# First two products of the first pass by chunks, and another order in the last channel

**Profiler page.** One profiled execution on the slowest core, in us unless ns is written; L12 is line 12 of the kernel. 1 busy time (PEld: TensorE's weight loads), 2 busy tenths in 40 slices (PEclk: granted clock), 3 DMA queues, 4 the chain that ended last, 5 costly groups with the idle time before them and its releaser, 6 DMA issues.

```text
span 2325.6 us, 41472 instructions
## 1 busy us (share of the span) xinstructions
PE 2298.1 (99%) x12066; PEld 1989.4 (86%) x12067; DVE 1024.5 (44%) x1945; ACT 650.2 (28%) x1001; POOL 664.7 (29%) x585
## 2 busy tenths in 40 slices
PE   8999999999999999999999999999999989999999
PEld 7788888888888888888888888888888879999998
DVE  6754333333332233333321111111211149999998
ACT  3432222122222222221222212212222224444443
POOL 2202111111111111111153150424200027777775
PEclk9999999999999999999999999999999999999999
DMA  5722333333222233333265464555444459999996
GB/s 186 224 73 79 88 87 87 87 92 92 78 78 78 61 90 87 87 87 88 92 191 165 126 186 122 154 158 157 120 121 120 123 165 316 317 317 318 317 317 236
DMA packets 311280, 346.96 MB, mean 149 GB/s; under 512 B 158211, under 2 KB 214596, under 8 KB 311236
## 3 DMA queue, kind: packets, MB, share of 16 engines
q1 hardware_dynamic: 107108, 210.90, 29.5%
q10 hardware_dynamic: 198496, 118.26, 17.5%
q0 software_dynamic: 5632, 17.24, 2.3%
HBM read 225.22 MB, written 121.08 MB: 149 GB/s over the span
## 4 chain that ended last, share of the span: by engine, by line
PE 97%; DMA 1%; DVE 1%; issue 0%; ACT 0%; ACTq 0%; SPq 0%; DVEq 0%; POOL 0%; POOLq 0%
PE pair L1757 12%; PE pair L1759 11%; PE pair L1758 11%; PE pair L1997 10%; PE pair L1944 10%; PE pair L1946 10%; PE pair L1945 10%; PE pair L1804 4%; PE pair L2002 4%; PE pair L1861 3%; PE pair L1773 2%; PE pair L1775 2%; PE pair L1774 2%; PE pair L1988 2%; PE pair L1809 2%; PE pair L1971 1%
## 5 line engine op out<-in xcount | busy, mean ns | idle before, releaser
L1944 PE MATMUL pair<-w,x_hi 128*128 x1040 | 404.7, 389 | 0.8 <-POOLq L881 0.8
L1945 PE MATMUL pair<-w,x_hi 128*128 x1040 | 404.6, 389 | 0.0
L1946 PE MATMUL pair<-w,x_lo 128*128 x1040 | 404.6, 389 | 0.0
L1757 PE MATMUL pair<-x_hi,m_hi 128*128 128x512 f32 x1024 | 404.1, 395 | 0.0
L1759 PE MATMUL pair<-x_hi,m_lo 128*128 128x512 f32 x1024 | 399.4, 390 | 0.0
L1758 PE MATMUL pair<-x_lo,m_hi 128*128 128x512 f32 x1024 | 399.2, 390 | 0.0
L957 ACT ACTIVATE x_out<-pair,b 128x512 f32<-128x512 f32 x128 | 88.2, 689 | 511.0 <-PE pair L1861 511.0
L1944 PEld LDWEIGHTS pair<-w,x_hi 128*128 128x128 f32 x1040 | 195.2, 188 | 41.6 <-issue 1.2
L1647 DVE TENSOR_TENSOR x_lo<-x_raw,x_hi 128x1024 fp32r<-128x1024 f32 x65 | 86.7, 1334 | 325.6 <-ACT x_hi L1050 325.6
L1946 PEld LDWEIGHTS pair<-w,x_lo 128*128 128x128 f32 x1040 | 195.2, 188 | 40.6
L1945 PEld LDWEIGHTS pair<-w,x_hi 128*128 128x128 f32 x1040 | 195.2, 188 | 40.5
(11 more groups left out here) (337 smaller groups left out, 4125.9 us busy)
## 6 DMA issues: line engine op xcount, KB each, us to landing
x_raw<-x_dram SPq DMA_DIRECT2D x132, 256.0 KB, 3.4
x_dram<-x_out ACTq DMA_DIRECT2D x260, 128.0 KB, 3.4
x_raw<-xt_dram SPq DMA_DIRECT2D x64, 512.0 KB, 5.9
x_dram<-x_out ACTq DMA_DIRECT2D x128, 256.0 KB, 2.6
out_dram<-out_sb ACTq DMA_DIRECT2D x64, 512.0 KB, 5.9
x_sb<-x_dram SPq DMA_DIRECT2D x62, 512.0 KB, 7.2
t_raw<-kpad_dram SPq DMA_DIRECT2D x64, 384.0 KB, 4.2
t_raw<-kpad_dram SPq DMA_DIRECT2D x64, 320.0 KB, 6.0
```

The source lines that it names most:

```text
L1757: pe.matmul(out, w_hi, v_hi, start=start, stop=False)
L1944: pe.matmul(out, slot_hi[:, k, :], hi, start=(k == 0), stop=False)
L1945: pe.matmul(out, slot_hi[:, k, :], lo, start=False, stop=False)
L1946: last = pe.matmul(out, slot_lo[:, k, :], hi, start=False, stop=(k == KB - 1))
```

**Starting point.**

| what | value |
|---|---|
| median of three runs | 2326.92 us |
| the profiled execution's own time, and its span | 2327.14 us, 2325.6 us |
| TensorE busy | 2298.1 us, 99% of the span |
| share of TensorE in the chain that ended last | 97% |
| first matmul starts | 8.14 us |
| matmuls of the first product, from start to start, 9.13 to 13.40 us | 0.43 us |
| the same, 14.30 to 19.77 us | 0.23 us |
| off-diagonal matmuls of the last channel (128x256), from start to start | 0.12 us |
| last matmul starts | 2319.68 us |
| ScalarE's copy of the last middle product | 2316.62 us, 0.37 us long |
| a 256 KB store issued from ScalarE's queue, issue to landing | 2.6 us (median) |

**Reference program.**

```python
x = x + x @ W.T + 2 * sum_e gate_e * (x @ A_e.T) @ B_e.T      # layer 0, top 2 of 8 experts
x = x + x @ W1.T + b1 + 2 * (x @ As[slot].T) @ Bs[slot].T     # layer 1, slot by batch
x = x + x @ W2[adapter_by_batch].T                            # layer 2
x = x + mask * (causal_conv(x, K) + D * x)                    # layer 3: 64 channels of 1024 steps, 128 batches
```

**Change tried.** In the first pass the blocks 0 and 1 are no longer made one after the other. One transfer brings the same chunk of both `s` blocks (128 KB), the next the chunk of `a1` (256 KB); ScalarE and VectorE split both, and TensorE does six matmuls, three for each block, per chunk. The chunks with the identity, 0 and 1, come last, and the last two chunks are done block by block. In the last channel TensorE does the off-diagonal square before the two halves, VectorE adds the middle product when the square is done, the second half of the output waits for these additions, and each half of the output is copied and stored by itself. The diff, without the lines that only adapt counters of semaphores:

```diff
--- before.py
+++ after.py
...
         assert nc.sbuf_base - s_start == 6 * s_size
-        s_parts = [[nc.alloc_sbuf_tensor_at(f"s{i}_{part}", [P, KB, P], F32R, offset=s_start + (2 * i + n) * s_size)
-                    for n, part in enumerate(("hi", "lo"))] for i in range(3)]
-        s_raw = [nc.alloc_sbuf_tensor_at(f"s_raw{i}", [P, KB, P], F32, offset=s_start + (2 * i + 1) * s_size)
-                 for i in range(3)]
+        s_all = nc.alloc_sbuf_tensor_at("s_all", [P, 3, 2, KB, P], F32R, offset=s_start)
+        s_all_raw = nc.alloc_sbuf_tensor_at("s_all_raw", [P, 3, 2, KB, P], F32, offset=s_start)
+        s_parts = [[s_all[:, i, part] for part in range(2)] for i in range(3)]
+        s_raw = [s_all_raw[:, i, 1] for i in range(3)]
...
+        pair_order = [*range(2, KB), 0, 1]
+
+        def times_loaded(g):
+
+            return g // 3 + (1 if g % 3 == 2 else 0)
+
         def on_diagonal(r):
...
-                load_s(0)
-                for j in range(KB):
+                for j in pair_order:
+                    sp.dma_start(s_all_raw[:, 0:2, 1, j, :], io["s0"][0:2, :, j, :].rearrange("n p c -> p n c")
+                                 ).then_inc(qa_loaded[j], 16)
                     sp.dma_start(q_raw[0][:, j, :], io["a1"][j]).then_inc(qa_loaded[j], 16)
-                load_s(1)
                 load_s(2)
...
                     if m < KB:
-                        pool.wait_ge(s_loaded[g % 3], 16 * (g // 3 + 1))
+                        if g < 2:
+                            pool.wait_ge(qa_loaded[g], 32)
+                        else:
+                            pool.wait_ge(s_loaded[g % 3], 16 * times_loaded(g))
                         blk = s_raw[g % 3][:, m, :]
...
                                         channel_multiplier=1, compare_op=ALU.is_equal, fill=0.0))
+                small_constants()
                 diag_s(0)
-                small_constants()
                 diag_s(1)
...
                 act.sem_inc(out_stored[1], 16)
-                s_hi(0)
-                for j in range(KB):
-                    act.wait_ge(qa_loaded[j], 16)
+                for j in pair_order:
+                    act.wait_ge(qa_loaded[j], 32)
                     act.copy(q_parts[0][0][:, j, :], q_raw[0][:, j, :]).then_inc(q_hi_ready, 1)
-                s_hi(1)
+                    if j < 2:
+                        act.wait_ge(s_diag, j + 1)
+                    act.copy(s_all[:, 0:2, 0, j, :], s_all_raw[:, 0:2, 1, j, :]).then_inc(s_hi_ready, 1)
                 for g in range(BLOCKS):
...
                         d_hi(h + 2, n % 2)
-                    store(h, n)
                     if h + 1 < STEPS:
+                        store(h, n)
                         take_mid(h + 1, 1 - n % 2)
                     if h + 2 < STEPS:
                         straighten(h + 2, n + 2, STEPS // XS)
+                last = STEPS - 1
+                for half in range(2):
+                    cols = slice(half * HALF, (half + 1) * HALF)
+                    act.wait_ge(out_ready, last * 2 + 5 + half)
+                    act.dma_start(io["out"][:, last, cols], out_sb[:, XS - 1, cols]).then_inc(y_stored[XS - 1], 16)
                 for n in range(XS):
-                    act.wait_ge(y_stored[n], 16 * (STEPS // XS + 1))
+                    act.wait_ge(y_stored[n], 16 * (STEPS // XS + 1 + n // (XS - 1)))
             @block.vector
             def _(dve):
                 def s_lo(g):
-                    dve.wait_ge(s_hi_ready, g + 1)
+                    dve.wait_ge(s_hi_ready, KB + g - 1)
                     dve.tensor_tensor(s_parts[g % 3][1][:], s_raw[g % 3][:], s_parts[g % 3][0][:], ALU.subtract
...
                 dve.sem_inc(b_ready, 2)
-                s_lo(0)
-                for j in range(KB):
-                    dve.wait_ge(q_hi_ready, j + 1)
+                for n, j in enumerate(pair_order):
+                    dve.wait_ge(q_hi_ready, n + 1)
                     dve.tensor_tensor(q_parts[0][1][:, j, :], q_raw[0][:, j, :], q_parts[0][0][:, j, :], ALU.subtract
                                       ).then_inc(q_ready, 1)
-                s_lo(1)
+                    dve.wait_ge(s_hi_ready, n + 1)
+                    dve.tensor_tensor(s_all[:, 0:2, 1, j, :], s_all_raw[:, 0:2, 1, j, :], s_all[:, 0:2, 0, j, :],
+                                      ALU.subtract).then_inc(s_ready, 1)
                 for g in range(BLOCKS):
...
                         finish(XS * i + n, n % 2, n)
-                for n in range(XS):
+                for n in range(XS - 1):
                     h = STEPS - XS + n
-                    if h + 1 < STEPS:
-                        u_lo(h + 1, 1 - n % 2)
+                    u_lo(h + 1, 1 - n % 2)
                     if h + 2 < STEPS:
                         turn_right(h + 2, n % 2, h // 2 + 2)
                     finish(h, n % 2, n)
+                def finish_last(h, par, slot):
+
+                    dve.wait_ge(mid_copied, h + 3)
+                    dve.wait_ge(straight, h + XS + 1)
+                    dve.wait_ge(y_done, h + 3)
+                    third = p_y[par][:, 2 * MID:3 * MID]
+                    fourth = p_y[par][:, 3 * MID:D]
+                    dve.tensor_tensor(third, third, mid[:, par, :], ALU.add).then_inc(y_mixed, 1)
+                    dve.tensor_tensor(fourth, fourth, mid[:, par, :], ALU.subtract).then_inc(y_mixed, 1)
+                    keeps = mask[:].bitcast(U32)
+                    for half in range(2):
+                        cols = slice(half * HALF, (half + 1) * HALF)
+                        dve.wait_ge(y_done, h + 4 + half)
+                        dve.sem_inc(dve_passed, 1)
+                        dve.copy_predicated(out_sb[:, slot, cols], keeps[:, cols], p_y[par][:, cols]
+                                            ).then_inc(out_ready, 1)
+
+                finish_last(STEPS - 1, 1, XS - 1)
+
             @block.tensor
...
-                def product(g, n, part, first=False):
-
-                    pe.wait_ge(s_ready, g + 1)
-                    if not first:
+                def first_pair():
+
+                    q_hi, q_lo = q_parts[0]
+
+                    def step(n, j):
+                        hi, lo = s_parts[n]
+                        out = p_block[n][:]
+                        pe.matmul(out, hi[:, j, :], q_hi[:, j, :], start=(j == pair_order[0]), stop=False)
+                        pe.matmul(out, hi[:, j, :], q_lo[:, j, :], start=False, stop=False)
+                        return pe.matmul(out, lo[:, j, :], q_hi[:, j, :], start=False, stop=(j == pair_order[-1]))
+
+                    for i, j in enumerate(pair_order[:-2]):
+                        pe.wait_ge(q_ready, i + 1)
+                        pe.wait_ge(s_ready, i + 1)
+                        for n in range(2):
+                            step(n, j)
+                    pe.wait_ge(q_ready, KB)
+                    pe.wait_ge(s_ready, KB)
+                    for n in range(2):
+                        for j in pair_order[-2:]:
+                            last = step(n, j)
+                        last.then_inc(block_done, 1)
+
+                def product(g, n, part):
+
+                    pe.wait_ge(s_ready, KB + g - 1)
+                    if g > 2:
                         pe.wait_ge(block_taken, g - 2)
                     hi, lo = s_parts[n]
                     q_hi, q_lo = q_parts[part]
                     for j in range(KB):
-                        if first:
-                            pe.wait_ge(q_ready, j + 1)
                         out = p_block[n][:]
...
                 pe.sem_inc(ranks_done, 1)
-                for g in range(3):
-                    product(g, g, 0, first=(g < 3))
-                for g in range(3, ROWS):
+                first_pair()
+                for g in range(2, ROWS):
                     if g == 4:
...
                         convolve(XS * i + n, n % 2)
-                for n in range(XS):
+                for n in range(XS - 1):
                     h = STEPS - XS + n
-                    if h + 1 < STEPS:
-                        turn(h + 1, n + 1, STEPS // XS)
+                    turn(h + 1, n + 1, STEPS // XS)
                     convolve(h, n % 2)
+
+                def convolve_last(h, par):
+                    u_hi, u_lo = u_parts[par]
+                    d_hi, d_lo = d_parts[par]
+                    t_hi, t_lo = t_parts[par]
+                    out = p_y[par]
+                    pe.wait_ge(left_ready, h + 1)
+                    pe.wait_ge(u_ready, h + 2)
+                    pe.wait_ge(d_ready, h + 2)
+                    pe.wait_ge(t_ready, h + 3)
+
+                    pe.wait_ge(mid_copied, h + 1)
+                    for w, t in ((d_hi, t_hi), (d_hi, t_lo), (d_lo, t_hi)):
+                        for j in range(2):
+                            last = pe.matmul(p_m[par][:, 0:MID], w[:, j, :],
+                                             t[:, 2 * MID - j * P:3 * MID - j * P],
```

(24 more changed lines are left out.)

**Forecast.** TensorE, busy for 99% of the span, was taken as the bound, so only the start and end could gain: 1.9 us each, 3.8 us in sum, giving 2323.1 us (0.16% faster), with a range of 2321.2 to 2325.6 us.

**Effect.** About level: a run takes 0.19% less time than it did.

| | before | after |
|---|---|---|
| median of 17 runs each | 2327.07 us | 2323.08 us (2321.66 to 2324.35) |
| ratio after/before, 95% interval | | 0.9981 (0.9975 to 0.9988) |
| the profiled execution's own time, and its span | 2327.14 us, 2325.6 us | 2321.94 us, 2320.5 us |
| TensorE busy | 2298.1 us | 2297.2 us |
| first matmul starts | 8.14 us | 6.45 us |

By the medians the time fell by 4.0 us, or 0.17%; the interval of the ratio is 0.12 to 0.25%. The profile after is of a lucky execution: its time lies 1.1 us under the median, and its span is 5.1 us shorter than the one before. Both ends of the run can be read in its timeline. Four rows of the kernel before, to compare with: the first matmul at the fast pitch, the 49th matmul, and the first and last of the last channel.

The account below looks back on a forecast made before the run.

Parts of the forecast that it names:

- The forecast of 1.9 us for each end: Start: earlier first matmul gains 1.9 us; end: less work and storing after the last matmul gains 1.9 us.
- the length of the slow stretch at the start: First matmuls: the slow pitch, 0.43 us per matmul, should last as long from the new start as from the old.
- The first matmul: Start: with 384 KB needed instead of 512 KB, put at 4.4 us, TensorE begins at about 6.2 us, not 8.14.
- Chunks come less evenly than forecast: Start, loading: further chunks were expected every 1.0 to 1.3 us.
- the forecast that TensorE is not starved: Start: six matmuls per chunk take 2.6 us early, 1.4 us later, against chunks every 1.0 to 1.3 us.
- The reload of the first buffer: After block 0, ending about 18.4 us: lo part ready at 24.9 us, TensorE asks at about 25.2; just fits.
- The strongest counter-case: Late first-buffer reload: 1 us pause, 13 slow matmuls (2.6 us), no start gain; 2328.6 us; any slower outcome had chance 0.05.
- The two additions and the first copy: End: only one copy of 0.70 us stays behind the last matmul before the store, 1.3 us less.
- The second half's wait for the additions: Last channel: TensorE's second half waits for VectorE's additions, costing some 0.2 us of the end's gain.
- The smaller store: End: the last store is 256 KB, about 2.7 us, instead of 512 KB at 3.5 us; 0.8 us less.

**Why the forecast of 2323.1 us came out.**

The main cause of the measured 4.0 us (2327.07 to 2323.08) is that TensorE, which works for 99% of the span, begins about 1.7 us earlier (first matmul at 8.14 us before, at 6.45 and 6.40 in two profiles after) and that less stands behind its last matmul (5.92 us before; 3.72 and 3.66 after). In the second profile of the changed kernel, whose slow start lasts as long as before, the account closes: the third block begins 1.84 us earlier, the stretch from there to the last channel is 0.18 us longer, and the last channel with all that follows takes 9.84 us instead of 11.78; together 3.6 us. The forecast of 1.9 us for each end had the mechanism right. One of its steps, the length of the slow stretch at the start, missed, and it is luck that the sum came within 0.1 us of the median: the interval of the measured gain is 2.8 to 5.8 us, and the end alone is worth 1.5 to 1.9. Point by point:

- **The two ends act by themselves.** The prediction gave each 1.9 us. With only the start changed the kernel took 2324.44 us, with only the end changed 2325.62, against 2327.50 before in the same runs: 3.1 and 1.9 us less, with intervals of about 0.9 to 5.1 us and -0.2 to 4.0 us. Their sum, 4.9, is more than the whole, 3.7 to 4.0 us in two measurements; the intervals cover the difference, and the traces are the finer measure.
- **Start.** The first matmul was put at 6.2 us and came at 6.29 to 6.69 in the profiles of the kernels that do not delay it. When the slow pitch at the beginning (0.43 us between matmuls instead of 0.23) lasts equally long, the third block's first matmul comes 1.84 us earlier; 1.9 was forecast. When TensorE was made to wait until 8.20 us, with everything else of the change in place, the time went from 2323.51 to 2325.43 us, so that only the end's gain was left. Doing the two products one after the other on the same chunks gave 2325.72 us, no better than the end's change alone: the early start counts only because six matmuls per chunk (2.56 us at the slow pitch) bridge the time to the next chunk.
- **The slow pitch was the step that failed in the first profile.** The prediction said that it would last as long from the new start as from the old. It lasted 3.54 us in one profile of the changed kernel and 5.61 in another, 5.69 before. Of the 5.1 us by which the span of the first profile is shorter, about 1.0 us is due to this ((5.69 - 3.54) x 0.47). How long it lasts in the other executions no run shows. In three more kernels with the new start and no long wait it lasted 3.80, 4.83 and 4.34 us, in one more with the old start 5.68, so that some tenths of the measured gain may come from a shorter slow pitch, which the forecast did not count.
- **Chunks come less evenly than forecast.** They came 1.1 to 1.9 us apart in the first profile and up to 2.1 in the second, instead of 1.0 to 1.3. There it cost nothing, since TensorE was slower still, but that was close: with only the start changed the second chunk came 2.8 us behind the first, and TensorE lost 0.2 us (its seventh and eighth matmuls came 0.54 and 0.56 us behind the ones before, instead of 0.43). So the forecast that TensorE is not starved held to within 0.2 us, and only because the first chunks met the slow pitch (2.6 us for six matmuls; 1.4 us at the fast one).
- **The reload of the first buffer just fits, as forecast:** its lo part was put at 24.9 us and TensorE's request at 25.2; in the two profiles they were 24.0 and 24.6, and 25.0 and 25.4. The strongest counter-case, a late reload that makes TensorE pause 1 us and fall back to the slow pitch, did not come. A pause of 1.04 us that the kernel before has at 84 us was followed by the fast pitch, 0.23 us, so that a late reload would have cost the pause and not necessarily the fall.
- **End.** The two additions and the first copy, 1.26 us, went off the end as forecast. The second half's wait for the additions was put at 0.2 us and cost 0.31 (5.86 to 6.17 us for the channel's matmuls). The smaller store was put at 0.8 us less; with the output in one store again the tail grew by 0.6 us (3.72 to 4.30), since 512 KB took 3.13 us twice and 3.48 once, and 256 KB 2.5 us in four profiles and 2.8 in one. From the first matmul of the last channel to the end it is 9.84 to 9.91 us in five profiles with the new end, 11.78 and 11.43 in two with the old. So the end is worth 1.5 to 1.9 us; which store of 512 KB is the usual one is open.

The Trainium skill, page "DMA: Bandwidth & Descriptors", section "Anatomy of one DMA — SWDGE (gpsimd) path", gives a transfer on that path a fixed cost of about 2.0 us and 436 GB/s above it; by that page the estimate is 3.2 us for 512 KB and 2.6 us for 256 KB. These traces agree, for stores from ScalarE's queue, from issue to the end of the run: 3.13 to 3.48 us and 2.5 to 2.8 us.

What stays open: from the 49th matmul to the last channel the two profiles of the changed kernel took 0.6 us less and 0.2 us more than the one before (2292.0 us). This stretch took 2291.3 to 2294.8 us over eight profiles, a spread about as large as the whole effect. One wait in it, for a lo part at 81 to 84 us, was 1.04 us before and 0.44 in both profiles of the change, but 1.06 in the kernel that differs from the change by its last store only; so it is not credited to the change. What sets the other small waits was not tried.

**What to carry to other kernels.**

Where one engine is busy for 99% of the span, look at what stands before its first and behind its last instruction: bring the first operands in pieces, and give the engine enough work per piece to reach the next one, as here two products per chunk; the early start without the second product gained nothing (2325.72 us, where the end's change alone gave 2325.62). At the end, put the part that another engine must finish first into the stream, and make the last store small. And for a change of a few microseconds, read the same landmark in two profiles of the same kernel before crediting the difference to the change.

**What the runs showed of the hardware.**

The length of the slow stretch at the start is not fixed by the kernel. All profiles begin with matmuls of 128x512 at 0.43 us from start to start, which fits the level of 1.2 GHz (512 columns in 0.427 us), and go over to 0.23 us, near that of 2.4 GHz. The change-over came 5.69 us after the first matmul before, 3.54 and 5.61 us after it in two profiles of one and the same kernel, and 7.56 us in the kernel that made the two products one after the other, whose TensorE waited for its second chunk. That this is the clock is read from the pitch: the rows' granted clock is 1.00 from 6 to 18 us in all eight profiles. Later, where a row does show 0.50 (in the kernel with only the start changed, at 142 us), a pair of matmuls took 0.49 us, and 0.26 at 1.00, nearly the same ratio. The load of the transfers does not explain the slow pitch: from 10 to 12 us the DMA share was 1.02 before, at the slow pitch, and 1.06 after, nearly all at the fast one. The Trainium skill, page "TensorE: Matmul & The Clock Gate", Part 1, section "What's actually happening", says that the number of slow matmuls at the start varies between runs of the same kernel. The traces agree: 8 and 13 slow matmuls in the two profiles of the change.

In two of the eight profiles the granted clock also fell in the middle of the run, near 140 us, behind a wait of TensorE of 1.9 to 2.1 us; in the kernel with only the start changed it stood at 0.50 from 140 to 143 us. The other six had the same wait and kept 1.00. A mean of 0.91 over the 20 us from 130 to 150 us is 1.8 us of work not done, about the size of what this execution lost against its median (2325.97 against 2324.44 us). In all eight the clock also falls between 1890 and 1930 us, to a mean of 0.83, and 0.79 in the kernel with one last store.
